# The first norm's statistics ahead of its rests on VectorE, the router's logits ahead of a turn on TensorE, and an earlier weight fetch in the last stage

### What does this kernel compute?

```python
h = tok(x)                                   # patches @ W + b, class token, positions, norm * gamma + beta
h = h + attn(layernorm(h))                   # 12 heads of 16, rope on q and k, causal softmax, w_proj
n = layernorm(h)
pc = softmax(n @ Wsc + bsc)                  # router of the common experts
pu = softmax(n @ Wsu + bsu)                  # router of the unique experts
common = ffn_of(argmax(pc), n)               # 192 -> 768 -> gelu -> 192, 4 experts
dropped = rank_within_expert(pc) >= capacity
out = h + common + dropped * ffn_of(argmax(pu), n)   # 4 other experts
```

### What was edited?

VectorE's step has `n1_lo` of an image behind the next step's `stats1`, where it stood at the end of the step before it (same image, so `i(1)` becomes `i(2)`). TensorE's step has `router` in front of the two `qk_turn` pieces. In the unique stage the SyncE queue's `fetch` is cut in two: the first weights and biases of a tile are fetched one tile earlier, the second ones where they were.

```diff
--- before.py
+++ after.py
@@ -793,10 +793,10 @@
                     scores(i(4), 3)
                     scores_t(i(5), 1)
                     att_turn(i(6))
+                    router(i(7))
                     qk_turn(i(2), 0)
                     qk_turn(i(2), 1)
 
-                    router(i(7))
                     project(i(6))
                     embed(i(0), 0)
 
@@ -1237,6 +1237,7 @@
                 def step(s):
                     i = s.image
                     stats1(i(1))
+                    n1_lo(i(2))
                     row_max(i(4), 1)
                     rope(i(2), 0)
                     rope(i(2), 1)
@@ -1256,7 +1257,6 @@
                     row_max(i(3), 0)
                     pieces(s.n, 1)
                     sum_rows(i(0), 1)
-                    n1_lo(i(1))
                 run_steps(step)
                 for n in (IMAGES + LAST, IMAGES + LAST + 1):
                     pieces(n, 0)
@@ -2073,7 +2073,7 @@
                     sp.dma_start(idx_in[tile.p][:], unique_list[bass.ds(row, TS)].rearrange("(p n) o -> p (n o)", n=2))\
                         .then_inc(idx_loaded[tile.p], 16)
 
-                def fetch(tile):
+                def fetch1(tile):
 
                     if tile is None or tile.static and tile.n < 2:
                         return
@@ -2085,6 +2085,12 @@
                     since(sp, gelu, tile, 3, -3)
                     sp.dma_start(b1b[p][:], b1[bass.ds(e, 1)].rearrange("e p n -> (e p) n"), cond=new)\
                         .then_inc(b1_loaded[p], 16)
+
+                def fetch2(tile):
+
+                    if tile is None or tile.static and tile.n < 2:
+                        return
+                    e, new, p = entry(sp, tile, 1, ALL_E - 1), entry(sp, tile, 2, 1) > 0, tile.p
                     since(sp, l2, tile, 1, -1)
                     sp.dma_start(w2b[p][:].bitcast(F32).rearrange("p q a n -> p q (a n)"),
                                  w_parts[bass.ds(e * QE + Q1, Q2)].rearrange("q p n -> p q n"), cond=new)\
@@ -2096,13 +2102,14 @@
 
                 def body(tile):
                     indices(tile(0))
-                    fetch(tile(2))
+                    fetch1(tile(1))
+                    fetch2(tile(2))
                 more = run(sp, body)
                 for i in range(2):
                     reg_wait(sp, idx_loaded[i], more * 16 + 32)
-                    reg_wait(sp, w1_loaded[i], more * 16 + 16)
+                    reg_wait(sp, w1_loaded[i], more * 16 + 16 * (2 - i))
                     reg_wait(sp, w2_loaded[i], more * 16 + 16)
-                    reg_wait(sp, b1_loaded[i], more * 16 + 16)
+                    reg_wait(sp, b1_loaded[i], more * 16 + 16 * (2 - i))
                     reg_wait(sp, b2_loaded[i], more * 32 + 32)
 
             @block.gpsimd
```

### What does the profiler show before the change?

The page is one execution under the profiler, slowest core; times in us unless marked ns, Lnnn a source line. Parts: engine busy times, 40 slices in busy tenths (PEclk is TensorE's granted clock), DMA queues, the critical chain, the costliest instruction groups (busy, mean ns, idle before and its releaser), DMA issues. The chain is left out here.

```text
span 1988.0 us, 52474 instructions
## 1 busy us (share of the span) xinstructions
PE 1740.0 (88%) x17731; PEld 1554.5 (78%) x17731; DVE 1482.3 (75%) x3796; ACT 1111.3 (56%) x2261; POOL 1223.7 (62%) x1653
## 2 busy tenths in 40 slices
PE   2689999999999999999999999835999999897986
PEld 2578788788888888788888787625999998897986
DVE  3468888888888888888888897446998555464554
ACT  1246666666666666666666665413555556464553
POOL 3446667777777778777777776350223665564674
PEclk9789999999999999999999999557999999998998
DMA  2344556666666666666666665555222665841652
GB/s 80 110 110 142 156 151 190 192 180 194 177 192 195 176 191 196 170 197 194 175 193 193 180 189 142 156 153 194 81 81 83 230 206 159 293 154 52 181 130 51
DMA packets 156452, 321.62 MB, mean 162 GB/s; under 512 B 40618, under 2 KB 98195, under 8 KB 156205
## 3 DMA queue, kind: packets, MB, share of 16 engines
q1 hardware_dynamic: 130508, 277.68, 46.5%
q0 software_dynamic: 25696, 40.79, 7.8%
HBM read 358.31 MB, written 124.48 MB: 243 GB/s over the span
## 5 line engine op out<-in xcount | busy, mean ns | idle before, releaser
L1081 DVE TENSOR_REDUCE s_row_max<-psum 100x4 f32<-100x800 f32 (+2 forms) x320 | 282.0, 898 | 17.5 <-PE psum L655 15.9
L1296 POOL TENSOR_TENSOR s_rstd<-s_var_eps,s_minus_half 100x2 f32<-100x2 f32 x192 | 137.2, 714 | 237.5 <-DVE s_var_eps L1026 234.5
L902 ACT ACTIVATE s_p_k<-psum 100x800 f32<-100x800 f32 (+2 forms) x320 | 240.5, 775 | 68.7 <-PE psum L683 68.7
L1658 POOL DMA_INDIRECT out_rows<-s_c_y,s_c_idx_out x106 | 107.2, 1011 | 228.9 <-DVE s_c_y L1854 203.5
L177 PE MATMUL psum<-s_w_first 128*100 128x192 f32 x768 | 205.6, 268 | 36.8 <-DVE s_w_first L976 34.3
L1331 POOL TENSOR_SCALAR_AFFINE_SELECT s_p_k<-s_p_k 100x400 f32<-100x400 f32 (+2 forms) x320 | 194.1, 617 | 68.4 <-DVE s_xs L1013 35.0
L179 PE MATMUL psum<-s_w_first 128*100 128x192 f32 x768 | 200.5, 261 | 0.0
L178 PE MATMUL psum<-s_w_first 128*100 128x192 f32 x768 | 199.9, 260 | 0.0
L1837 DVE TENSOR_TENSOR s_c_act_lo<-s_c_act,s_c_act_hi 128x512 fp32r<-128x512 f32 x159 | 107.6, 692 | 118.0 <-ACT s_c_act_hi L1812 116.5
L1805 ACT ACTIVATE s_c_act<-psum,s_c_b 128x256 f32<-128x256 f32 x318 | 132.8, 468 | 104.9 <-DMA s_c_b<-in_b 47.8
L1357 POOL DMA_INDIRECT sorted_rows<-s_packed,s_pos_common x128 | 136.7, 1068 | 79.2 <-issue 50.4
(11 more groups left out here) (274 smaller groups left out, 6137.2 us busy)
## 6 DMA issues: line engine op xcount, KB each, us to landing
s_c_w<-w_parts SPq DMA_DIRECT2D x35, 1536.0 KB
s_c_w<-w_parts SPq DMA_DIRECT2D x35, 1152.0 KB
s_x_in<-in_x SPq DMA_DIRECT2D x64, 600.0 KB, 5.4
s_w_first<-w_parts SPq DMA_DIRECT2D x19, 1536.0 KB
s_q_stack<-qk_dram SPq DMA_DIRECT2D x384, 75.0 KB, 2.6
s_k_stack<-qk_dram SPq DMA_DIRECT2D x384, 75.0 KB, 2.6
s_u_w<-w_parts SPq DMA_DIRECT2D x18, 1536.0 KB
s_c_rows<-sorted_rows SPq DMA_DIRECT2D x53, 452.0 KB, 3.5
```

The lines of the kernel that those rows point to most:

```text
L902: ins = act.activation(dst.rearrange("p (s a) q -> p a s q", a=2), t_banks[:, :, at0:at0 + (b - a) * n].rearrange("p a (s q) -> p a s q", ...
L1081: ins = dve.tensor_reduce(rmax[at.u % 2][:, t, 0:HEADS].rearrange("p (a s) -> p a s", a=2)[:, :, a:b], s_banks[:, :, at0:at0 + (b - a) * n ...
L1296: pool.tensor_tensor(rstd[n][:], var_eps[n][:], half[:], ALU.pow).then_inc(root_done[n], 1)
```

### How long did it take before?

| | |
|---|---|
| median of 3 runs | 1994.73 us |
| profiled execution, time / span | 1989.76 / 1988.0 us |
| busy over the span: PE, DVE, ACT, POOL | 88%, 75%, 56%, 62% |
| attention stage, 700 to 900 us: PE, DVE, ACT, POOL busy in 200 us | 188.98, 174.72, 128.07, 151.90 us |
| granted TensorE clock there | 1.00 |
| unique stage, 1900 to 1988 us: PE busy in 88 us, granted clock | 64.00 us, 0.89 |

### What did the forecast say?

TensorE was taken to set the attention stage's pace, so only its idle time, about 1 us a step, could be won. 1994.7 - 37 (0.6 us over 62 steps) - 5 (unique stage) = 1953 us, range 1934 to 1980.

### Faster or slower?

Faster: a run takes 2.6% less time than it did.

The kernel after takes 1944.66 us, the median of 4 runs (1941.3 to 1946.87), against 1995.15 us before. The ratio is 0.9742 with a 95% interval of 0.9714 to 0.9769: 2.6% faster, 50 us.

What follows compares the result with a forecast made beforehand.

Steps and rivals of the forecast that it cites:

- TensorE sets the step, so only its idle time can be won: Attention stage: TensorE busy 188.98 of 200 us, a step 18.87 us; only about 1 us idle a step can be won.
- two TensorE waits a step: Attention stage: 0.41 us before values' product plus 0.36 before rotated rows' turn, 0.77; 0.6 taken over 62 steps, 37 us.
- The statistics fit the gap, the rests (`n1_lo`) are hardly later: VectorE, attention step: 1.1 us of statistics fit the 1.19 us wait; rests start hardly later, statistics end about 1.6 earlier.
- the case that would have made it slower: Attention steps: statistics overrun the wait by 0.5 us, delaying rests and q, k products; 32 us lost, 2027 us; slower 0.03.
- ScalarE's copies and the rotated sums: Attention stage: behind the statistics' chain, ScalarE (waiting 2.2 us a step) copies attention outputs earlier, GpSimd reaches rotated sums earlier.
- The router's move covers the turn's wait in any case: TensorE, attention step: router's matmuls in front of the rotated rows' turn cover its 0.36 us wait in any case.
- The earlier fetch of the first weights, 5 us forecast: Unique stage: TensorE stood 12.4 us before first-layer products; fetched one tile earlier, weights mostly there; shared transfers, so 5 us.

### Why was the prediction right?

The forecast was 1953 us with a range of 1934 to 1980 and 0.9 for a gain; measured were 1944.66 us, 50 us less than before. **The main cause is that the embedding's statistics now run in the gap in which VectorE waited for ScalarE's copy of the turned rows.** With that order alone the kernel took 1961.4 us, ratio 0.983 (0.977 to 0.990), about 32 us of the 50, and the two waits of TensorE at the end of the statistics' chain fell with it: before the turn of the rotated rows from 35.1 to 12.5 us in the whole kernel, before the values' product from 23.6 to 0.3. The two other parts, each alone, gave 0.998 (the router's move) and 0.9965 (the fetch). The three ratios multiply to 0.978, just above the interval of the whole, 0.974 (0.971 to 0.977); the interval of the statistics alone, 13 us either way, is wide enough to take in the difference. The kernel with the statistics and the fetch, without the router's move, took 1945.0 us, 47 us less than before; with 7 us for the fetch that leaves 40 for the statistics. So their part is 32 to 40 us.

- **TensorE sets the step, so only its idle time can be won: right of the idle time, and not the whole of the gain.** The forecast added up two TensorE waits a step, 0.41 us before the values' product and 0.36 before the turn of the rotated rows, and took 0.6 of the 0.77 us, as some would come back as other waits. Over 24 steps TensorE's idle time fell by 0.57 us a step. Both waits were gone in them (18.5 us in all before), and 5.3 us, 0.22 a step, did come back, before the projection and before a unit of the scores (L647). But the step fell by 0.82 us, from 18.75 to 17.93, since TensorE's busy time fell too, by 0.25 us a step, with as many matmuls. The forecast had no term for that. Single products took as long as before (those of 128x192 elements 0.25 to 0.27 us in both), so they overlap more when fewer stops lie between them; that the stops are the reason is argued, not shown. Over the 62 steps of the forecast this extra is about 15 us; less 6.5 us in the long steps told of below, it makes up for the difference between 37 us forecast and 45.4 us seen in the stage. So the forecast of the idle time came out, and the time lay in the range with a gain and a loss that it had not named. That the median step fell by 0.76 us, nearly the sum of the two waits, is chance: the median lies between two kinds of steps.
- **The statistics fit the gap, the rests (`n1_lo`) are hardly later: right.** VectorE's wait before the rests fell from 46.7 us in 50 times to 3.2 in 3. The rests end 0.7 us later within the step, and TensorE's product that reads them starts without a wait. So the case that would have made it slower, rests that hold back the q and k products, did not arise: TensorE waited for them once, 0.2 us.
- **Why the statistics' place counts, and not just any work in the gap.** With row maxima put in the gap and the statistics behind the rests, VectorE's wait was filled as well, yet the kernel took 2083.5 us. The statistics feed GpSimd's root, behind which the causal mask and the rotated sums queue; ended 0.8 us later, they made TensorE wait 0.67 us a step for the mask, and the wait before the values' product stayed. A step grew by 1.59 us on average, but TensorE's idle time only by 0.36, as the turn's wait went; the other 1.23 us are busy time, at a granted clock of 0.92 on average where it was 1.00. The statistics are the head of a chain through two more engines, and each of these, in order, also holds back what is queued behind its piece. The prediction named ScalarE's copies and the rotated sums as what hangs on the chain, and missed the mask.
- **The router's move covers the turn's wait in any case: true and worth next to nothing.** With it alone the turn's wait in the whole kernel fell from 35.1 to 14.7 us, but a new wait of 20.5 us stood before the projection, whose operand the router had been covering: 1987.7 us, ratio 0.998 (0.996 to 1.000). With the statistics moved the turn's wait is gone already; the full change without the router's move took 1945.0 us against 1944.7 with it. The prediction did not count this wait twice, so its sum was not hurt.
- **The earlier fetch of the first weights, 5 us forecast: a little undersized.** Alone it measured 0.9965 (0.9947 to 0.9982), 7 us, and the unique stage fell from 143.2 to 134.5 us. Of the 12.4 us before the first layer's products, all went; in the full change 5.1 us of waits for gathered rows took their place in part.
- **What was given back.** With a shorter step the SyncE queue, which issues the transfers in order, has hardly any slack. Its waits of the kernel after, 300 to 1150 us:

```profile
SPq L455 <- DMA max_dram<-s_row_max_t: 188.8, 46, 5.6
SPq L451 <- ACT s_row_max_t L890: 60.4, 44, 2.1
SPq L407 <- ACT s_qkt_hi L882: 28.1, 20, 3.2
```

and of the kernel before:

```profile
SPq L407 <- ACT s_qkt_hi L882: 140.9, 46, 4.1
SPq L451 <- ACT s_row_max_t L890: 92.2, 45, 2.3
SPq L455 <- DMA max_dram<-s_row_max_t: 88.2, 45, 3.5
```

Before, the queue waited 140.9 us for work to be ready; after, 28.1 us, and it stands twice as long, 4.1 us a step, for its own small store of the maxima to land. So its expert weight chunk is issued later in the step: it was at 805.07 with the step's first product at 799.90, 5.2 us in, and is at 813.53 with 804.89, 8.6 us in. In both steps the store of the maxima is issued 4.1 us ahead of that product; the load behind it came 2.4 us ahead of it before and comes 0.5 us after it now, which is 2.9 of the 3.4 us. Why the store takes longer to land is not shown. When the chunk lands late, ScalarE stands, then TensorE, and then the clock falls. In the kernel after:

```profile
711.59 0.51 ACT L924 CAST s_w_part<-s_w_raw 128x384 fp32r<-128x384 f32 x1 [1.81 <-DMA s_w_raw<-in_w_experts]
...
714.23 0.64 PE L599 MATMUL psum<-s_w_hi,s_w_first 128*100 128x384 f32 x1 [2.29 <-ACT s_w_first L864]
```

The step that ends there took 21.12 us and the next 19.66. Three steps over 19.3 us in this trace cost 6.5 us over a step of 18 us; with the statistics alone there were eight, 22.5 us, and ScalarE waited 11 times for a chunk instead of 3. The kernel before had neither. This also spreads the times: 1934 to 1966 us in the three trial kernels that have the statistics moved and another part of the change undone, against 1985 to 2001 before. That the queue's lateness is the cause of the long steps is read from traces; no kernel that gives the queue more slack was run. The counts of the long steps and of ScalarE's waits for a chunk go together over the traces. Whether the router's move really makes them rarer stays open, since each kernel was traced once.

### What carries over to other kernels?

When an in-order engine waits for another one, put into the gap the piece that is ready and starts the longest chain through other engines, and check that what it displaces ends before its reader: here 1.2 us of statistics in a gap of 0.9 to 1.2 us were worth 1.7%, and other work of that length in the same gap, with the statistics later, cost 4.6%. A piece moved to cover one wait was often covering another where it stood; look at what its old neighbour waits for before counting the gain. And once the limiting engine runs faster, look at the queue that issues the transfers: its slack was the next thing to go.

### What did the runs show of the hardware?

**A short wait can cost more than itself.** With the mask late, a wait of 0.67 us a step came with 3.7 us at a granted clock of 0.54 (the granted clock was 0.92 on average), and a step grew by 1.59 us, of which TensorE was idle for 0.36 and busy for 1.23. The kernel before idles about 1 us a step in three pieces (0.41, 0.36 and 0.38 us in the step from 425.17 us, over 4 us apart) and keeps 1.00; here two waits, of 0.59 and 0.40 us, lie within 2.8 us ahead of the fall. The Trainium skill, "TensorE: Matmul & The Clock Gate", section "What's actually happening", says that the clock is gated by how busy the engine has been, between two rates; the traces here agree, with 0.50 behind a gap of 3.8 us without a matmul.

**A short VectorE instruction can last as long as a GpSimd one beside it.** In the kernel after, in order of time:

```profile
813.57 1.08 POOL L1331 TENSOR_SCALAR_AFFINE_SELECT s_p_k<-s_p_k 100x1000 f32<-100x1000 f32 x1
813.68 1.00 DVE L1025 TENSOR_SCALAR s_neg_mean<-s_mv 100x2 f32<-100x2 f32 x1
...
814.66 0.56 DVE L1101 TENSOR_TENSOR s_att_t_lo<-psum,s_att_t_hi 96x400 fp32r<-96x400 f32 x1
```

A negation of 2 numbers per partition, 0.17 us elsewhere (at 805.42), took 1.00 us and ended with the mask on GpSimd; the rest that the projection needs started only behind it. In the kernel before the instruction behind it, an addition of the same size, took 1.13 us (809.38) beside the same mask. The Trainium skill, "SBUF — State Buffer", section "Who interferes with whom", says that such an instruction can share a port pair with GpSimd and that the one to come second blocks until the first has ended. The trace agrees: 813.68 + 1.00 = 814.68 against 813.57 + 1.08 = 814.65.
